# Input conversion of an attention and mixture-of-experts kernel: first tile scaled from PSUM by ScalarE, later tiles converted in wide instructions

### What is the reference?

```python
def _div_clamp_fp8(x, scale):
    y = jnp.clip(x.astype(jnp.float32) / scale, -448.0, 448.0)
    y = y.astype(jnp.bfloat16).astype(jnp.float32)
    return y.astype(jnp.float8_e4m3fn).astype(jnp.float32)

def _fp8_linear_pertensor(x, wq, w_scale, in_scale):
    xq = _div_clamp_fp8(x, in_scale)
    return jnp.einsum('bsi,oi->bso', xq * in_scale, wq) * w_scale

def _L0_xattn_ref(hidden_states, cond, ...):
    ln_out = _ln(hidden_states, ln_w, ln_b)
    q  = _ln(_fp8_linear_pertensor(ln_out, wq,  wq_scale,  q_in_scale),  qln_w,  qln_b)    # per head
    k  = _ln(_fp8_linear_pertensor(ln_out, wk,  wk_scale,  k_in_scale),  kln_w,  kln_b)
    v  = _fp8_linear_pertensor(ln_out, wv, wv_scale, v_in_scale)
    core = _gqa(q, k, v)                                                                   # self-attention
    qx = _ln(_fp8_linear_pertensor(ln_out, wqx, wqx_scale, qx_in_scale), qxln_w, qxln_b)
    kx, vx = jnp.split(jnp.einsum('bsi,oi->bso', cond, w_kv_x), 2, axis=-1)
    xout = _gqa(qx, _ln(kx, kxln_w, kxln_b), vx)                                           # cross-attention
    catq = _div_clamp_fp8(jnp.concatenate([core, xout], axis=-1), proj_smooth)
    return jnp.einsum('bsi,oi->bso', catq, wproj) * (proj_in_scale * proj_w_scale)

x = x + _L0_xattn_ref(_layernorm(x), ctx_2048, ...)
x = x + moe(_layernorm(x))          # 8 experts, top 2 of them, and a shared one; width 256
```

### What was edited?

For the first tile, ScalarE reads the transposed input in PSUM eight times and writes all four scaled inputs straight into `xs`, with the layer norm's weight and bias folded into the scale (`fold_scale`, `fold_shift`, two new small VectorE products). VectorE quantises k, then q, then v and qx together; the high halves of q, v and qx come from ScalarE. For later tiles, the transposes and `zT` move from j = 2 to j = 1 of the tile before, ahead of the last projection of that step on TensorE. One VectorE instruction at the end of j = 1 scales all four inputs (128x1024), j = 2 quantises all four in five instructions and ends with one product `xw` (128x1024, float32); in j = 3 ScalarE writes all high halves in one activation and VectorE subtracts the low halves in four instructions. `xp` has two buffers. The work on qx in j = 0 and 1 is gone.

```diff
-        xp = sb("xp", [P, 4, 2, KC, P], F16)
+        xp = sb("xp", [P, 2, 4, 2, KC, P], F16)
+        xw = sb("xw", [P, 4, KC, P])
@@ ScalarE
+                def first_halves(count, s, tys):
+                    act.wait_ge(s, count)
+                    for ty in tys:
+                        for c in range(KC):
+                            last = act.activation(xp[:, 0, ty, 0, c, :], xq[:, ty, c, :], ACT.Copy,
+                                                  scale=in_factor[:, ty, c:c + 1])
+                    last.then_inc(first_high, 1)
...
+                if (t, j) == (0, 0):
+                    first_halves(5, first_others, (TV, TX))
...
-                if has(t + 1) and j == 2:
+                if has(t) and has(t + 1) and j == 3:
+                    act.wait_ge(xqkv_step, by(8, t + 1, 7))
+                    act.wait_ge(proj_done, by(16, t - 1, 16))
+                    act.activation(xp[:, (t + 1) % 2, :, 0, :, :], xw[:, :, :, :], ACT.Copy).then_inc(high_ready, 1)
+
+                if (t, j) == (-1, 2):
+                    act.wait_ge(z_transposed, 1)
+                    act.wait_ge(fold_made, 2)
+                    for ty in (TK, TQ, TV, TX):
+                        for c in range(KC):
+                            last = act.activation(xs[:, ty, c, :], bank[T_BANK[0]][:, c * P:c * P + P], ACT.Identity,
+                                                  scale=fold_scale[:, ty, c:c + 1], bias=fold_shift[:, ty, c:c + 1])
+                        last.then_inc(first_scaled, 1)
...
+                    first_halves(5, first_queries, (TQ,))
+
+                if has(t) and has(t + 1) and j == 1:
                     act.wait_ge(z_transposed, by(1, t + 1, 1))
@@ VectorE
+                def wide_product():
+                    by_kind = "p a c n -> p (a c) n"
+                    dve.wait_ge(xqkv_step, by(8, t + 1, 6))
+                    dve.tensor_tensor(xw[:, :, :, :].rearrange(by_kind), xq[:, :, :, :].rearrange(by_kind),
+                                      in_factor[:, :, :].rearrange("p a c -> p (a c)").unsqueeze(2).broadcast_to([P, 8, P]),
+                                      ALU.mult).then_inc(xqkv_step, 1)
...
+                    def yhi():
+                        dve.wait_ge(high_ready, by(1, t, 1))
+                        for ty in (TK, TQ, TV, TX):
+                            last = dve.tensor_tensor(xp[:, (t + 1) % 2, ty, 1, :, :], xw[:, ty, :, :],
+                                                     xp[:, (t + 1) % 2, ty, 0, :, :], ALU.subtract)
+                        last.then_inc(xqkv_step, 1)
...
-                if has(t) and j == 0:
-                    dve.wait_ge(zT_ready, by(1, t, 1))
-                    scaled_input(TX).then_inc(xx_step, 1)
...
                 xpull()
+                if has(t) and has(t + 1) and j == 2:
+                    wide_product()
                 xhi()
                 xlo()
+                if has(t) and has(t + 1) and j == 1:
+                    dve.wait_ge(zT_ready, by(1, t + 1, 1))
+                    dve.tensor_tensor(xs[:, :, :, :], zT[:, :, :].unsqueeze(1).broadcast_to([P, 4, KC, P]),
+                                      inv_in[:, :].rearrange("p (a c) -> p a c", c=KC).unsqueeze(3).broadcast_to([P, 4, KC, P]),
+                                      ALU.mult).then_inc(xqkv_step, 1)
@@ TensorE
-                if has(t + 1) and j == 2:
+                if has(t + 1) and j == (2 if t < 0 else 1):
                     pe.wait_ge(ln1_step, by(3, t + 1, 3))
                     pe.wait_ge(qkT_ready, by(12, t1, 3 * j1 + 3))
                     transposes(T_BANK[0], lambda i: zln[:, i * P:i * P + P], 2).then_inc(z_transposed, 1)
```

More of the change, by code:

```diff
@@ L106, in bass_xattn_moe @@
         inv_in = sb("inv_in", [P, 8])
+        fold_scale = sb("fold_scale", [P, 4, KC])
+        fold_shift = sb("fold_shift", [P, 4, KC])
         inv_smooth = sb("inv_smooth", [P, 32])
@@ L213, in bass_xattn_moe @@
         spread_done, up_done, down_done = sem("spread_done"), sem("up_done"), sem("down_done")
+        high_ready = sem("high_ready")
         zT_ready, condT_ready, raw_ready, v_ready = sem("zT_ready"), sem("condT_ready"), sem("raw_ready"), sem("v_ready")
@@ L219, in bass_xattn_moe @@
         combs_ready, tanh_done = sem("combs_ready"), sem("tanh_done")
-        first_in = sem("first_in")
+        first_in, first_queries, first_others = sem("first_in"), sem("first_queries"), sem("first_others")
+        fold_made, first_scaled, first_high = sem("fold_made"), sem("first_scaled"), sem("first_high")
         ln1_step, xqkv_step, xx_step = sem("ln1_step"), sem("xqkv_step"), sem("xx_step")
@@ L628, in step @@
                     act.activation(pT[:, :, :].rearrange("p g n -> p (g n)"), bank[T_BANK[1]][:, :], ACT.Copy).then_inc(pT_ready, 1)
-                if has(t + 1) and j == 2:
+                if has(t) and has(t + 1) and j == 3:
[10 more added lines that the diff above has]
+                        last.then_inc(first_scaled, 1)
+                    act.wait_ge(first_scaled, 4)
+                    act.sem_inc(zT_ready, 1)
+                    first_halves(5, first_queries, (TQ,))
+                if has(t) and has(t + 1) and j == 1:
                     act.wait_ge(z_transposed, by(1, t + 1, 1))
-                    act.wait_ge(xx_step, by(8, t, 1))
                     act.wait_ge(xqkv_step, by(8, t, 1))
@@ L712, in peaks @@
                 dve.tensor_tensor(out_scale[:, :], vec[:, V_PW:V_PW + 1], vec[:, V_PI:V_PI + 1], ALU.mult).then_inc(tab_step, 1)
+                dve.wait_ge(tab_step, 1)
+                by_kind = inv_in[:, :].rearrange("p (a c) -> p a c", c=KC)
+                for dst, first in ((fold_scale, V_LNW), (fold_shift, V_LNB)):
+                    dve.tensor_tensor(dst[:, :, :], by_kind, vec[:, first:first + KC].unsqueeze(1).broadcast_to([P, 4, KC]),
+                                      ALU.mult).then_inc(fold_made, 1)
                 dve.wait_ge(abs_turned, 1)
@@ L748, in hi @@
                     dve.wait_ge(s, by(8, t, k + 6))
[L749 to L752, removed]
                     for ty in tys:
                         for c in range(KC):
-                            last = dve.tensor_scalar(xp[:, ty, 0, c, :], xq[:, ty, c, :], in_factor[:, ty, c:c + 1], None,
+                            last = dve.tensor_scalar(xp[:, 0, ty, 0, c, :], xq[:, ty, c, :], in_factor[:, ty, c:c + 1], None,
                                                      ALU.mult)
@@ L762, in lo @@
                         for c in range(KC):
-                            last = dve.scalar_tensor_tensor(xp[:, ty, 1, c, :], xq[:, ty, c, :], in_factor[:, ty, c:c + 1],
-                                                            xp[:, ty, 0, c, :], ALU.mult, ALU.subtract)
+                            last = dve.scalar_tensor_tensor(xp[:, 0, ty, 1, c, :], xq[:, ty, c, :], in_factor[:, ty, c:c + 1],
+                                                            xp[:, 0, ty, 0, c, :], ALU.mult, ALU.subtract)
                     last.then_inc(s, 1)
@@ L868, in step, with first_low @@
                 xclip = xbinade = xmagic = xpush = xpull = xhi = xlo = nothing
-                def first_inputs():
[L871 to L879, removed]
+                def first_low(s, count, ty):
+                    dve.wait_ge(s, count)
+                    for c in range(KC):
+                        last = dve.scalar_tensor_tensor(xp[:, 0, ty, 1, c, :], xq[:, ty, c, :], in_factor[:, ty, c:c + 1],
+                                                        xp[:, 0, ty, 0, c, :], ALU.mult, ALU.subtract)
+                    return last
@@ new lines, in first_inputs, with parts @@
+                def first_inputs():
+                    def parts(s, a, b):
+                        kinds = "p a b c -> p (a b c)"
+                        return quantise(s, 0, xs[:, a:b].rearrange(kinds), xm[:, a:b].rearrange(kinds),
+                                        xq[:, a:b].rearrange(kinds), 8, 0, nothing)
+                    dve.wait_ge(first_scaled, 1)
+                    for part in parts(first_in, TK, TK + 1):
+                        part()
+                    dve.wait_ge(first_in, 5)
+                    for c in range(KC):
+                        last = dve.tensor_scalar(xp[:, 0, TK, 0, c, :], xq[:, TK, c, :], in_factor[:, TK, c:c + 1], None,
+                                                 ALU.mult)
+                    last.then_inc(first_in, 1)
+                    first_low(first_in, 6, TK).then_inc(first_in, 1)
+                    dve.wait_ge(first_scaled, 2)
+                    for part in parts(first_queries, TQ, TQ + 1):
+                        part()
+                    dve.wait_ge(first_scaled, 4)
+                    vclip, vbinade, vmagic, vpush, vpull = parts(first_others, TV, TX + 1)
+                    vclip()
+                    vbinade()
+                    first_low(first_high, 1, TQ).then_inc(first_queries, 1)
+                    vmagic()
```

(52 more changed lines are left out.)

### Where does the old version spend its time?

One profiled execution on the slowest core, in us unless ns is written; L12 is line 12 of the kernel. 1 busy time (PEld: TensorE's weight loads), 2 busy tenths in 40 slices (PEclk: granted clock), 3 DMA queues, 4 the chain that ended last, 5 costly groups with the idle time before them and its releaser, 6 DMA issues.

```text
span 286.0 us, 6292 instructions; the slowest of 8 cores (281.1 to 286.0 us)
## 1 busy us (share of the span) xinstructions
PE 250.6 (88%) x2071; PEld 183.3 (64%) x2071; DVE 226.1 (79%) x738; ACT 171.6 (60%) x406; POOL 160.5 (56%) x333
## 2 busy tenths in 40 slices
PE   2387689879788986999999999999999979999996
PEld 1034364546445563868887667778776759998995
DVE  5876669988989999899787899998766787676441
ACT  2135489577868947495764958695828696521320
POOL 6427689477585937672929264936666361222141
PEclk9995999979999997999999999999999999999999
DMA  5999999970000003000000001000000000000000
GB/s 80 173 186 249 274 329 235 247 133 2 0 2 0 21 4 85 2 1 2 0 3 0 18 3 39 0 2 2 3 0 18 2 18 2 3 1 2 15 5 18
DMA packets 6896, 15.63 MB, mean 55 GB/s; under 512 B 1424, under 2 KB 3568, under 8 KB 6736
## 3 DMA queue, kind: packets, MB, share of 16 engines
q0 software_dynamic: 2304, 5.24, 11.7%
q1 hardware_dynamic: 4560, 9.99, 11.4%
HBM read 19.60 MB, written 0.52 MB: 70 GB/s over the span
## 4 chain that ended last, share of the span: by engine, by line
PE 61%; DVE 19%; ACT 8%; issue 4%; SPq 3%; DMA 3%; POOL 2%; ACTq 0%; DVEq 0%
PE bank L1233 17%; PE bank L1195 9%; PE bank L1245 8%; PE bank L1158 6%; PE bank L1186 6%; PE bank L1314 5%; PE bank L1207 4%; DVE stats L817 3%; PE bank L1358 3%; DVE raw L827 2%; SPq L365 2%; PE bank L1116 2%; ACT raw L688 2%; DVE xp L763 2%; ACT cat L586 2%
## 5 line engine op out<-in xcount | busy, mean ns | idle before, releaser
L1195 PE MATMUL bank<-w_attn,xp 128*128 128x512 f16 x192 | 56.5, 424 | 11.5 <-DVE xp L763 8.4
L1233 PE MATMUL bank<-xnT,w_up 128*128 128x128 f32 x448 | 55.1, 277 | 0.0
L1233 PEld LDWEIGHTS bank<-xnT,w_up 128*128 128x128 f32 x448 | 52.3, 192 | 1.2
L453 POOL TENSOR_TENSOR act_ff<-gu,combs 128x256 f32<-128x256 f32 x28 | 21.1, 757 | 49.5 <-DVE gu L860 37.2
L817 DVE BATCH_NORM_STATS2 stats<-raw 128x6 f32<-128x128 f32 x192 | 41.2, 278 | 6.1 <-ACT raw L556 5.9
L1158 PEld LDWEIGHTS bank<-ident,raw 128*128 128x128 f32 x192 | 24.4, 151 | 25.1 <-DVE raw L827 10.2
L1158 PE MATMUL bank<-ident,raw 128*128 128x128 f32 x192 | 32.4, 295 | 7.9 <-DVE raw L827 4.8
L586 ACT ACTIVATE cat<-bank,inv_smooth 128x128 bf16<-128x128 f32 x128 | 35.7, 384 | 5.3 <-PE bank L1207 5.3
L548 ACT ACTIVATE qkT<-bank,vec,ln_scale 128x512 f32<-128x512 f32 x48 | 38.1, 795 | 0.8 <-PE bank L1158 0.7
L1195 PEld LDWEIGHTS bank<-w_attn,xp 128*128 128x128 f16 x192 | 18.5, 106 | 31.1 <-issue 16.5
L556 ACT ACTIVATE raw<-bank 128x512 f32<-128x512 f32 x48 | 29.2, 609 | 14.1 <-PE bank L1195 11.7
(11 more groups left out here) (129 smaller groups left out, 446.4 us busy)
## 6 DMA issues: line engine op xcount, KB each, us to landing
w_attn<-in_w_blocks POOLq DMA_DIRECT2D x12, 256.0 KB, 11.5
w_kv<-in_kv_blocks SPq DMA_DIRECT2D x4, 512.0 KB, 10.1
w_proj<-in_proj_blocks POOLq DMA_DIRECT2D x4, 512.0 KB, 14.1
w_up<-in_w1T SPq DMA_DIRECT2D x1, 1760.0 KB, 16.3
w_up<-in_w3T SPq DMA_DIRECT2D x1, 1760.0 KB, 24.5
w_down<-in_w SPq DMA_DIRECT2D x1, 1664.0 KB, 28.1
xin<-in_x SPq DMA_DIRECT2D x4, 128.0 KB, 5.4
cin<-in_cond SPq DMA_DIRECT2D x4, 128.0 KB, 4.7
```

Source lines behind the costliest of these rows:

```text
L1195: last = nc.tensor.matmul(dst, xp[:, ty, part, c, :], w_attn[:, i, c, :], start=(c == 0 and part == 0), stop=(c == KC - 1 and part == 1))
L1233: last = nc.tensor.matmul(dst, w_up[:, w, c, at:at + P], xnT[:, fu % 2, c, :], start=(c == 0), stop=(c == KC - 1))
```

### What were the times without the change?

| | |
|---|---|
| median of 3 runs | 287.17 us |
| the profiled execution's own time | 287.86 us |
| its span (slowest of 8 cores; the others from 281.1) | 286.0 us |
| PE (TensorE matmul) busy | 250.6 us, 88% |
| DVE (VectorE) busy | 226.1 us, 79% |
| ACT (ScalarE) busy | 171.6 us, 60% |
| POOL (GpSimd) busy | 160.5 us, 56% |
| the chain that ended last | PE 61%, DVE 19%, ACT 8%, issue 4%, SP queue 3%, DMA 3% |
| 60.1 to 72.0 us, busy | PE 11.04, DVE 9.53, ACT 8.54 of 11.90 us, PE clock 0.86 |
| 72.0 to 82.0 us, busy | PE 7.65, DVE 9.10, ACT 6.54 of 10.00 us |
| 187.8 to 202.0 us, busy | PE 14.20, DVE 12.17, ACT 10.26 of 14.20 us |

### What was predicted before the run?

The prediction took VectorE as the limit around the input conversion in tiles 0 and 1, and TensorE for most of the chain from 110 us. Its terms along the path summed to -2.9 us, giving 284.3 us, range 281.7 to 287.4.

### Did it help?

New time over old: 1.0148, so slower.

The changed kernel takes 290.77 us (median of 4 runs, 290.10 to 291.75), the kernel before beside it 286.99 us (4 runs, 285.65 to 287.58). The ratio is 1.0148, with a 95% interval of 1.0109 to 1.0186: slower by 3.8 us by the medians. The forecast was 284.3 us, at most 287.4.

What follows compares the result with a forecast made beforehand.

Steps and rivals of the forecast that it cites:

- VectorE as the limit in tiles 0 and 1: Around the input conversion in tiles 0 and 1 VectorE was taken as the limit; from 110 us TensorE carries most.
- From tile 0 to 1: VectorE chain between these tiles: scalings, high and low halves go, product, subtractions and one more quantised input come: -1.4 us.
- Step (1, 0) loses the work on qx: Quad 0 of tile 1: qx's scaling and quantising, about 2 us, go; TensorE slack under 1 us; counted -1.0 us.
- From tile 1 to 2 nothing: No gain: TensorE starts on the expert_rows copies, a fixed series of transfers behind the end of tile 0's attention.
- From tile 2 to 3: Between these tiles TensorE's 0.88 us idle for the low halves was to go: -0.9 us.
- In (2, 1) the transposes wait: Quad 1 of tile 2: last projection stands behind a transpose needing zln; VectorE nearly in time: +0.2 us.
- The first tile: Start: k about 0.5 us earlier, but v's low half and the head statistics wait behind ScalarE's activations: +0.2 us.
- The strongest way to the slower side: Second quads, tiles 0 to 2: TensorE waits about 1.6 us for zln, delaying exponentials; 288.5 us; slower by over 0.3%: 0.16.

### Why was the prediction wrong?

The main cause of the measured outcome: the new product of 128x1024, 1.3 us on VectorE, stands at the end of the third quad's quantising, ahead of the add that closes a tile's attention and of the next quad's statistics. With that one instruction moved behind the add the kernel took 288.1 us in place of 290.8 (before 287.1); with the product cut to 4 of 128 tokens in its old place 287.8 us. Most of the loss then passes through the series of transfers that builds `expert_rows`, a table that the experts need, queued behind that add: with these issued early the changed kernel took 287.2 us and the kernel before 285.6 us. Part of what passes there is TensorE's clock, which fell to 1.2 GHz behind the wait for these transfers on all eight cores, against four before.

Below, a step (t, j) runs quad j of tile t, and "the stretch to" a step is the time from one quad's score matmuls to those in that step, as the median of the cores.

- **VectorE as the limit in tiles 0 and 1.** The main losses do come from the order of VectorE's work, but the account by durations was wrong. VectorE's busy time fell by 9 us (226.1 to 217.1) and the time rose.
- **From tile 0 to 1: six scalings, high and low halves out, a product and subtractions in, -1.4 us.** This step failed, in sign: the stretch to (1, 0) grew by 1.0 us. I counted 1.3 us for the scalings as saved. They filled the wait for the exponential: without them VectorE idled 0.7 us there, and 0.4 to 0.5 us came back (one core, third quads of tiles 0 and 1). The product was 1.3 us in place of my 1.1 (the other one of that size, the scaling of all four inputs, 1.4), the four subtractions 1.44 in place of 1.3, and quantising four kinds in place of three 0.5 us more. What I took off lay beside the path or in another quad; what I added lay ahead of the statistics. In the fourth quad the row maxima came 1.0 us later (3.09 us behind the scores, against 2.06), and ScalarE's normalisation, which the next scores wait for, 1.1 us later (8.02 against 6.93), while VectorE's own, behind the shorter halves, came 0.1 us earlier (6.59 against 6.71). With the product cut to 4 tokens 0.7 us of the 1.0 were gone again.
- **Step (1, 0) loses the work on qx, -1.0 us.** Right in kind, mis-sized: the stretch to (1, 2) shrank by 0.6 us. TensorE had little slack there, as said.
- **From tile 1 to 2 nothing, since a fixed series of transfers sets the start.** The mechanism was right, 12.3 us from the add before and 12.4 after on one core (medians of the cores 12.3 and 12.8), and the conclusion was the costliest error. A fixed series behind an event passes on every delay of the event: the add of tile 0 ends 1.5 us later (95.4 to 96.9 us, medians). I had read the series as a floor, not as a lever, and had not asked what the change puts ahead of its start. On top came TensorE's clock: it idled longer for the copies (2.40 to 3.39 us on one core), and the next projection took 1.87 us in place of 1.02; from that projection to the scores the cores took 7.65 to 9.14 us, where before four of them had taken 6.2 us. The stretch to (2, 0) grew by 2.7 us. The stretch ahead of it, to (1, 3), grew by 0.6 us, which the sum didn't have either; with the product cut it was 0.8 us shorter again.
- **From tile 2 to 3, -0.9 us for the wait that ends.** The wait of 0.88 us did end, but the transposes behind the projection then waited for VectorE and ScalarE, 0.24 and 0.36 us on one core: -0.25 us. The same product ahead of the add of tile 1 cost up to 0.8 us one stretch earlier, in that to (2, 3), where TensorE waited 0.82 us for the second norm's output, a wait that the sum didn't have; 0.5 us of it came back with the product moved behind the add.
- **In (2, 1) the transposes wait for the next tile's normalised input (`zln`), +0.2 us.** Right in kind, mis-sized: a wait of 0.51 us, and the stretch to (2, 2) grew by 0.82 us, 0.27 us of it the transposes themselves, which came from the next step. With them put behind the projection, that stretch was 0.6 us shorter.
- **The first tile, +0.2 us.** Right in kind, +0.4 us: k and q come earlier (the first projection at 9.83 us in place of 10.59 on one core), v's low half waited 2.65 us for ScalarE.
- **The strongest way to the slower side** was a wait of TensorE of 1.6 us for `zln` in each second quad. The kernel was slower, but by another way. The place of these transposes has a part of another kind: with them put behind the projection the slowest core stayed at 290.7 us (4 runs, 289.1 to 292.4), but the median core's span was 285.7 us in place of 288.1: 0.6 us of that is the stretch to (2, 2), and most of the rest comes from four cores on which the low clock fell ahead of the wait for the transfers, and not again behind it, so that they took 6.2 to 6.3 us from the first projection to the scores.

The Trainium skill, "VectorE: DVE Perf Modes", in the section on the TRN2 errata, gives (N+151)/0.96 ns for an fp32 addition of two tensors, which is 1.22 us for N = 1024, as an estimate by that page. The product in tile 2's third quad, the shortest of the changed kernel, took 1.23 us, which agrees, though it multiplies bf16 by fp32; the mean was 1.32 us.

Open: how the last 0.3 us of the stretch to (1, 0) split between the quantising of a fourth kind and the 0.33 us that the cut product still took; how much of the loss at (2, 0) is the later add and how much the clock, as no run held one still; and what is behind each part of the 1.5 us that still divide the two kernels when neither is tied to the transfers. By the stretches the parts are +0.4 us at the start, +1.1 to (1, 0), -0.6 to (1, 2), +0.6 to (1, 3), +0.4 to (2, 2), +0.8 to (2, 3) and -0.2 each to (2, 0) and (3, 0); as medians of the cores they add up to more than the slowest cores differ by.

### What carries over to other kernels?

Price an instruction by where it stands. Work that fills a wait is worth the wait's end, not its duration, so look at what the engine would do in its place; and for every instruction added, name the next one behind it that another engine or queue waits for. A fixed series of transfers shields nothing: it hands on each delay of the event that starts it, and idle time of TensorE for it can cost the clock as well. A low clock ahead of such a wait cost nothing here, as the transfers set the end of the wait all the same; behind it, it cost 1.6 us (7.8 against 6.2 us from the first projection to the scores): so compare the cores' clocks, and the median core beside the slowest, before a total is read as the effect of an edit.

### What did the runs show of the hardware?

Wide VectorE instructions and GpSimd's normalisation of four heads slowed each other where they met. GpSimd on core 1 after, step (1, 2), under VectorE's last two quantising instructions and the product:

```profile
93.17 3.83 POOL L500 TENSOR_SCALAR raw<-raw,rstd,shift 128x128 f32<-128x128 f32 x4
```

In the kernel before the same four took 2.55 us in this step of this core; in step (3, 0) of the changed kernel, with VectorE mostly idle, 1.87 us. Over the whole kernel the mean rose from 517 to 588 ns per instruction (64 of them), and GpSimd's busy time from 160.5 to 166.3 us, though its program is the same; with the product cut to 4 tokens the mean was 562 ns. VectorE's instructions of 1024 elements in the same meeting took 0.82 us (0.69 us in tile 2, where GpSimd was idle), and the product 1.36 us (1.23 us there). That the cause is a shared port was not tested.
